# Reordering the tail and the head of each chunk in a chunked delta-rule recurrence

**Profile.** One profiled execution on the slowest core, in us unless ns is written; L12 is line 12 of the kernel. 1 busy time (PEld: TensorE's weight loads), 2 busy tenths in 40 slices (PEclk: granted clock), 3 DMA queues, 4 the chain that ended last, 5 costly groups with the idle time before them and its releaser, 6 DMA issues. The chain is left out here.

```text
span 4256.7 us, 73414 instructions
## 1 busy us (share of the span) xinstructions
PE 3482.5 (82%) x25558; PEld 2318.1 (54%) x25558; DVE 2459.5 (58%) x4659; ACT 1813.3 (43%) x3924; POOL 1738.5 (41%) x1911
## 2 busy tenths in 40 slices
PE   4788888888888888887997788888887878978787
PEld 2566666666666666666886444444453534435353
DVE  3676766666666766665555736364553527355452
ACT  3554554554545555553454524243342415234241
POOL 1566665565666656563222504141322404132240
PEclk7898888888888889888998999999999989989998
DMA  5010010110000001112224000000002000000000
GB/s 158 19 29 29 29 29 28 29 28 14 20 25 29 28 29 29 29 28 108 101 99 132 8 6 16 6 16 1 11 1 85 1 21 11 1 31 1 21 1 15
DMA packets 127510, 138.29 MB, mean 32 GB/s; under 512 B 76928, under 2 KB 106768, under 8 KB 120592
## 3 DMA queue, kind: packets, MB, share of 16 engines
q1 hardware_dynamic: 127120, 133.29, 10.2%
HBM read 92.10 MB, written 41.17 MB: 31 GB/s over the span
## 5 line engine op out<-in xcount | busy, mean ns | idle before, releaser
L1578 PE MATMUL f_mm<-f_wqkv,f_X 128*128 128x512 f32 x768 | 364.2, 620 | 92.2 <-ACT f_qk_all L1797 43.6
L1681 PE MATMUL f_mm<-f_cen,f_w 128*128 128x512 f32 x768 | 348.1, 613 | 35.1 <-ACT f_cen L1862 22.4
L901 DVE SCALAR_TENSOR_TENSOR r_conv<-r_p,r_cw,r_conv 128x256 f32<-128x256 f32 x612 | 286.3, 481 | 132.3 <-ACT r_conv L649 117.8
L1946 POOL TENSOR_TENSOR f_PR<-f_PR,f_rinv 128x1024 f32<-128x1024 f32 (+1 forms) x128 | 214.9, 1679 | 304.3 <-DVE f_rinv L2032 303.1
L1578 PEld LDWEIGHTS f_mm<-f_wqkv,f_X 128*128 128x128 f32 x768 | 143.4, 197 | 280.0 <-issue 187.0
L1922 POOL TENSOR_TENSOR f_qk_all<-f_qk_all,f_sqr_rot 128x1024 f32<-128x1024 f32 x64 | 150.3, 2349 | 333.7 <-DVE f_sqr_rot L1988 333.7
L1839 ACT ACTIVATE f_PR<-f_sim,f_nmax 128x256 f32<-128x256 f32 (+1 forms) x512 | 221.7, 445 | 142.7 <-DVE f_nmax L2014 124.0
L1681 PEld LDWEIGHTS f_mm<-f_cen,f_w 128*128 128x128 f32 x768 | 149.4, 196 | 235.7 <-issue 197.2
L435 PE MATMUL r_p<-r_xn_w,r_wa 128*128 128x256 f32 x544 | 185.2, 514 | 111.0 <-DVE r_XO L912 73.7
L678 ACT ACTIVATE r_w_rows<-r_t 128x512 f32<-128x512 f32 x256 | 140.1, 596 | 287.6 <-PE r_t L462 287.4
L1937 POOL TENSOR_TENSOR f_X<-f_x_next,f_X 128x1024 f32<-128x1024 f32 x16 | 30.3, 1895 | 542.5 <-SPq L1739 309.9
(11 more groups left out here) (230 smaller groups left out, 8791.4 us busy)
## 6 DMA issues: line engine op xcount, KB each, us to landing
g_o_in<-o_d SPq DMA_DIRECT2D x18, 1024.0 KB, 5.6
r_bt<-beta_d SPq DMA_DIRECT2D x17, 1024.0 KB, 6.8
o_d<-r_V SPq DMA_DIRECT2D x16, 1024.0 KB, 5.0
r_btk<-betak_d SPq DMA_DIRECT2D x34, 256.0 KB, 4.8
r_xn_w<-xn_d SPq DMA_DIRECT2D x18, 256.0 KB, 5.8
g_xn_in<-xn_d SPq DMA_DIRECT2D x18, 256.0 KB, 2.8
x_d<-g_x SPq DMA_DIRECT2D x17, 256.0 KB, 3.4
xf_d<-g_xf SPq DMA_DIRECT2D x17, 256.0 KB, 2.0
```

What stands on the lines that cost most here:

```text
L901: ins = dve.scalar_tensor_tensor(out=conv[:, s, :, :], in0=src[:, :, tap:tap + WT], scalar=c_w[:, cc, tap:tap + 1], in1=conv[:, s, :, :], ...
L1578: m = pe.matmul(b.ps[:, :], X[:, u, k, off:off + P], w_qkv[:, k, kind * INNER:(kind + 1) * INNER], start=(k == 0), stop=(k == KC - 1))
L1681: m = pe.matmul(b.ps[:, :], w_1[:, k, col:col + P], cen[:, u, k, :], start=(k == 0), stop=(k == KC - 1))
L1946: pool.tensor_tensor(pr, pr, ri, ALU.mult).then_inc(s["scaled"], 1)
```

**Timings so far.**

| | before |
|---|---|
| time, median of 3 runs | 4245.73 us (4243.65 to 4262.38) |
| time of the profiled execution | 4258.46 us |
| its span | 4256.7 us |
| busy PE / DVE / ACT / POOL, whole span | 82% / 58% / 43% / 41% |
| mean granted clock of TensorE | 0.899 |
| busy PE / DVE / ACT / POOL, 900 to 1300 us | 337.06 / 269.39 / 201.63 / 244.06 us of 400 us |

**Computes.**

```python
q = silu(causal_conv4(x @ Wq.T)); k = silu(causal_conv4(x @ Wk.T)) * DK**-0.5
v = silu(causal_conv4(x @ Wv.T))
a = sigmoid(x @ Wa.T + ba)            # decay, one for each head and value channel
beta = sigmoid(x @ Wb.T + bb)

def step(S, ins):                     # S: batch, head, 64, 128
    q_t, k_t, v_t, a_t, b_t = ins
    read = einsum('bhk,bhkv->bhv', k_t, S)
    err = read - v_t
    S = a_t[:, :, None, :] * S - b_t[:, :, None, None] * k_t[..., None] * err[:, :, None, :]
    o_t = einsum('bhk,bhkv->bhv', q_t, S)
    return S, o_t
```

**Patch.** The 24 projections of a window are dealt 6, 3, 3 to each of its two chunks, where they were dealt 7, 3, 3 and 7, 2, 2. The state reads and the turned reads lie in other PSUM banks, and their SBUF copies in other room. On TensorE the update of the second half of the state comes before the first state read, both reads come before both turns, the projections no longer wait for the scaled reads, and the coefficient product of sub-block 2 follows the first cross product; ScalarE's copy of it moves in the same way. There are two filling matmuls for three.

```diff
-    SLOT = ((("a", 0, GATE, 0), ("a", 1, GATE, 1), ("a", 2, GATE, 0), ("a", 3, GATE, 1),
-             ("q", 0, RAW, 0), ("k", 0, CONV, 1), ("k", 1, CONV, 0)),
-            (("q", 1, RAW, 0), ("k", 2, CONV, 1), ("k", 3, CONV, 0)),
-            (("v", 0, RAW, 0), ("q", 2, CONV, 1), ("q", 3, CONV, 0)),
-            (("a", 4, GATE, 0), ("a", 5, GATE, 1), ("a", 6, GATE, 0), ("a", 7, GATE, 1),
-             ("v", 5, RAW, 0), ("v", 1, CONV, 1), ("v", 2, CONV, 0)),
-            (("v", 3, CONV, 0), ("v", 4, CONV, 1)),
-            (("v", 6, CONV, 0), ("v", 7, CONV, 1)))
+    SLOT = ((("a", 0, GATE, 1), ("a", 1, GATE, 0), ("a", 2, GATE, 1), ("a", 3, GATE, 0), ("k", 0, CONV, 1), ("k", 1, CONV, 0)),
+            (("q", 0, RAW, 1), ("k", 2, CONV, 0), ("k", 3, CONV, 1)),
+            (("q", 1, RAW, 0), ("q", 2, CONV, 1), ("q", 3, CONV, 0)),
+            (("a", 4, GATE, 1), ("a", 5, GATE, 0), ("a", 6, GATE, 1), ("a", 7, GATE, 0), ("v", 0, CONV, 1), ("v", 1, CONV, 0)),
+            (("v", 2, RAW, 1), ("v", 3, CONV, 0), ("v", 4, CONV, 1)),
+            (("v", 5, RAW, 0), ("v", 6, CONV, 1), ("v", 7, CONV, 0)))
...
-    CONV_GROUPS = ((("k", 0), ("k", 1)), (("k", 2), ("k", 3)), (("q", 2), ("q", 3)), (("q", 0), ("q", 1), ("v", 0)),
-                   (("v", 1), ("v", 2)), (("v", 3), ("v", 4), ("v", 5)), (("v", 6), ("v", 7)), ())
+    CONV_GROUPS = ((("k", 0), ("k", 1)), (("k", 2), ("k", 3)), (("q", 2), ("q", 3)), (("q", 0), ("q", 1)),
+                   (("v", 0), ("v", 1)), (("v", 3), ("v", 4), ("v", 2)), (("v", 6), ("v", 7)), (("v", 5),))
...
-        reads = coef[:, 2:4, :, :, :].rearrange("p j n k x -> p (j n k x)")[:, 0:1024].rearrange("p (h n) -> p h n", h=2)
-        R_PS = ((G_PS[:, 0, :], G_PS[:, 1, :]), (T_PS[0][:, :], T_PS[1][:, :]))
-        XS_PS = ((P_PS[0][:, :], P_PS[1][:, :]), (G_PS[:, 0, :], G_PS[:, 1, :]))
+        room = coef[:, 2:4, :, :, :].rearrange("p j n k x -> p (j n k x)")
+        reads = ((room[:, 0:512], room[:, 512:1024]), (room[:, 1024:1536], prod[:, :, :, :].rearrange("p z c n -> p (z c n)")[:, 0:512]))
+        R_PS = ((P_PS[0][:, :], P_PS[1][:, :]), (flat(1), P_PS[0][:, :]))
+        XS_PS = ((T_PS[0][:, :], T_PS[1][:, :]), (G_PS[:, 0, :], G_PS[:, 1, :]))
@@ pe_turn_w @@
-                if j == 0 and half == 0:
-                    pe.wait_ge(read_act, at.n(3, 3, back=1))
-                elif j == 0:
-                    pe.wait_ge(read_dve, at.n(1, 1, back=1))
+                if j == 0:
+                    pe.wait_ge(xs_used, at.n(2, 1))
@@ pe_state_read, r == 1 @@
-                pe.wait_ge(kt_copied, nxt.n(2, 2))
+                pe.wait_ge(read_act, at.n(3, 2))
@@ pe_chunk @@
-            pe.wait_ge(xs_used, at.n(2, 1))
             pe_project(pe, nwin, slot)
+            pe_turn_w(pe, at, 0)
+            pe_cross(pe, at, 1)
             pe.wait_ge(xs_used, at.n(2, 2))
             pe_gq(pe, at, 2)
-            pe_turn_w(pe, at, 0)
-            pe_cross(pe, at, 1)
             pe_project(pe, nwin, slot + 1)
...
-            pe_fill(pe, 3)
+            pe_fill(pe, 2)
...
             pe_update(pe, at, (2, 3))
+            pe_update(pe, at, (4, 5, 6, 7))
             pe_state_read(pe, at, 0)
-            pe_update(pe, at, (4, 5, 6, 7))
+            pe_state_read(pe, at, 1)
             pe_turn_read(pe, at, 0)
-            pe_state_read(pe, at, 1)
             pe_turn_read(pe, at, 1)
@@ act_chunk @@
             act_project(act, nwin, slot)
-            act_coef(act, at, 2)
             act_w(act, at, 0)
             act_out(act, at, 0)
+            act_coef(act, at, 2)
             act_block_diag(act, own, at)
...
             for f in range(4):
                 act_state(act, at, f)
-            act_read(act, at, 0)
+            if at.m == 1:
+                act_silu(act, nwin, group + 3)
             for f in (4, 5):
                 act_state(act, at, f)
+            act_read(act, at, 0)
             act_read(act, at, 1)
-            act_silu(act, nwin, group + 3)
+            if at.m == 0:
+                act_silu(act, nwin, group + 3)
@@ pool_products @@
+            if j == 2:
+                pool.wait_ge(xs_done, at.n(2, 2))
@@ pool_chunk @@
+            pool_decay_w(pool, at, 1)
             pool_coef(pool, own, at, 2)
-            pool_decay_w(pool, at, 1)
@@ dve_chunk @@
-            for f in range(8):
+            for f in range(5):
                 dve_fade(dve, at, f)
             dve_conv(dve, own, nwin, group + 3, 0, 1)
+            for f in range(5, 8):
+                dve_fade(dve, at, f)
+            dve_conv(dve, own, nwin, group + 3, 1)
             for f in (6, 7):
                 dve_state(dve, at, f)
             dve_read(dve, at)
-            dve_conv(dve, own, nwin, group + 3, 1)
```

More of the change, by code:

```diff
@@ L261, in recurrence @@
     RAW_TILES = [i for i, tile in enumerate(TILES) if tile[2] == RAW]
-    K_DONE, Q_DONE, V_HALF, V_DONE = 4, 8, 12, 16
+    K_DONE, Q_DONE, V_HALF, V_DONE = 4, 8, 13, 16
     GROUP_AT = [sum(len(group) for group in CONV_GROUPS[:n]) for n in range(len(CONV_GROUPS) + 1)]
@@ L517, in pe_turn_read @@
                 for i in range(4):
-                    mm = pe.transpose(XS_PS[r][hh][:, i * P:(i + 1) * P], reads[:, hh, i * P:(i + 1) * P], id_sb[:, :])
+                    mm = pe.transpose(XS_PS[r][hh][:, i * P:(i + 1) * P], reads[r][hh][:, i * P:(i + 1) * P], id_sb[:, :])
             mm.then_inc(xs_done, 1)
@@ L700, in act_read @@
             act.wait_ge(read_done, at.n(2, r + 1))
-            act.wait_ge(xs_done, at.n(2, r + 2))
+            act.wait_ge(xs_done, at.n(2, r + 1))
             for hh in range(2 - r):
-                nc.scalar.activation(reads[:, hh, :], R_PS[r][hh], ACT.Copy).then_inc(read_act, 1)
+                nc.scalar.activation(reads[r][hh], R_PS[r][hh], ACT.Copy).then_inc(read_act, 1)
         def act_coef(act, at, j):
@@ L966, in dve_read @@
             dve.wait_ge(read_done, at.n(2, 2))
-            dve.wait_ge(xs_done, at.next().n(2, 1))
-            dve.tensor_copy(reads[:, 1, :], R_PS[1][1]).then_inc(read_dve, 1)
+            dve.wait_ge(xs_done, at.n(2, 2))
+            dve.wait_ge(gq_done, at.next().n(4, 2))
+            dve.tensor_copy(reads[1][1], R_PS[1][1]).then_inc(read_dve, 1)
         def dve_chunk(dve, own, at):
@@ L1032, in _ @@
                     pe_state_read(pe, BEFORE, r)
+                for r in range(2):
                     pe_turn_read(pe, BEFORE, r)
@@ L1043, in _ @@
                     act_silu(act, FILL, slot + slot // 3, first=True)
-                    if slot == 2:
-                        act_silu(act, FILL, 3, first=True)
+                    if slot % 3 == 2:
+                        act_silu(act, FILL, slot + slot // 3 + 1, first=True)
                 act_block_diag(act, own, BEFORE)
```

**Forecast.** It took a ring in the recurrence (state update, read, turned reads, VectorE's scaling, solves) as the bound. Near 8 us a chunk removed, less slips of about 3.2 us and some, nets about 4.5, 32 times: 145 us; 4100 us, between 4030 and 4200.

**After the run.** Change in run time: -2.7%.

The changed kernel takes 4135.5 us (median of four runs, 4117.23 to 4153.69), the one before, on the same chip, 4251.73 us (4243.65 to 4262.38). The ratio is 0.9725, with a 95% interval of 0.9675 to 0.9775: 2.75% faster.

The account below looks back on a forecast made before the run.

Parts of the forecast that it names:

- TensorE's wait for the scaled reads at the chunk's head: At each chunk's start TensorE waits for VectorE to scale the turned reads; claimed removed, about 3.5 us a chunk.
- the waits between the state reads: Waits of 1.19 and 0.89 us before a read and a turn; claimed mostly gone, 2 us.
- the pause: TensorE's wait before the projections, which start at clock 0.50; without it the clock may stay up, counted as nothing.
- The projection taken out of the first slot: One projection of seven leaves the chunk's first slot: 1.0 to 1.5 us saved, as four took 6.28 us.
- One filling matmul of three: One fill of three goes: 1.0 to 1.4 us saved, from 4.45 us for three at half clock.
- The loss between first and second turned W: Coefficient product follows the 2.00 us cross product; block-diagonal copy, SiLUs and key rows slip by about 3.2 us.
- the third tile: The third projection tile of the middle slots; claimed to add some time to what is given back, without a figure.

**Why the prediction came close in time and missed the main cause.**

The prediction was 4100 us, between 4030 and 4200, and faster; 4135.5 us were measured. The main cause of the gain is TensorE's clock in the second chunk of each window, and the prediction counted nothing for the clock. It looked at the clock only where the chunk's projections start, not behind the idle time ahead of the third turned W. That the time came close was luck.

**The main cause.** Dealing the projections 6, 3, 3 to both chunks in place of 7, 2, 2 to the second puts a third projection where TensorE had sat idle 2.35 us. Behind that idle time the granted clock had gone from 1.00 to 0.50 for 13.6 us in each of the 16 windows, so that the stretch between the third and the fourth turned W took 15.46 us for 9.30 in the first chunk. One useless matmul in the idle time, with nothing else changed, brought 15.46 down to 9.33 us and the kernel from 4265.4 to 4158.8 us. The new deal alone brought 4075.7 us, ratio 0.9568, a larger gain than the whole change with its 0.9725. So 107 of the deal's 190 us go with the clock behind that gap; the other 83 are spread over the shorter first slot, the tail and the start ahead of the loop, and were not taken apart further. The Trainium skill, "TensorE: Matmul & The Clock Gate", Part 1, puts it that "the default state is throttled, and activity releases the throttle". The run with the added matmul agrees, with 0.56 before and 1.00 with it. But once the clock had fallen, TensorE was busy 13.3 of 13.6 us at 0.50 before it came back.

**The step that failed: what is removed.** The prediction took near 8 us off each chunk, 5.5 of it from TensorE's wait for the scaled reads at the chunk's head and the waits between the state reads. The first was priced at 3.5 us, which is its longest case; its mean was 2.4 (73.7 us over 31). It did go. But from the fourth turned W to the next chunk's projections, where both kinds of wait lay, the time is 16.36 us for 16.66. The turned reads end 1.6 us later behind the fourth turned W than before (15.82 us for 14.18), so the removed wait was mostly moved. The reason is that the first read, 1.4 us, had stood in the time that VectorE needs for the last fades. With the update first, that time is idle (2.3 us a chunk), and the second read then waits 1.4 us for the copy of the first. The clock, which the prediction hoped might stay up without the pause, is at 0.50 for 5.4 us between the fourth turned W and the end of the turned reads in the mean, for 2.3 before. Putting the first read back ahead of the update in the changed kernel gave 1.2% (ratio 0.9609 for 0.9725); ScalarE's copy of the read moved back with it, so the two are not told apart.

**One tile less and one fill less.** The projection taken out of the first slot was priced at 1.0 to 1.5 us a chunk, about right: with the new deal alone the stretch from the projections to the first turned W lost 1.8 us, with the clock there at 0.87 for 0.82. One filling matmul of three was priced at 1.0 to 1.4 us from three at half clock, 4.45 us. At full clock three take 2.84 us and two 1.98, so one is 0.9 us; taking it out shortened its stretch by 0.7 us and the kernel by 24.7 us (4075.7 to 4051.1), 0.8 us a chunk.

**What is given back.** The loss between first and second turned W, foreseen as 3.2 us for the coefficient product and its copy behind the cross product, and something for the third tile, was 4.2 us, by the mechanism named: ScalarE waits 2.14 us for the moved product and all that follows slips. Moving the product back cut the stretch by 3.7 us; the third tile's share, in the kernel with the new deal alone, is 0.5 us. As the first turned W then comes 1.8 us later and the tail grows, the kernel gained about 1% by it, from ratio 0.9725 to 0.9621.

**The sum.** Of the predicted 4.5 us a chunk, 145 us in all, about 2 were waits removed less what is given back, the rest the shorter slot and the fill. That balance in fact loses: with the new deal and two fills but without the reordering the kernel took 4051.1 us, ratio 0.9504, so the reordering costs 2.3%, 2.5 us a chunk. The deal (4.3%) and the fill (0.65%) carry the gain. The time came out near the forecast because a gain that was left out, the clock's, made up for one that was not there. Moving back the product and putting back the read each gave about 1%; the two together were not tried, nor which of the banks could stay.

**What to carry to other kernels.**

Look at the granted clock by stretches of a few microseconds before pricing a removed wait: an idle time of TensorE of 2.35 us cost 6 us in the stretch behind it, and a dummy matmul in it tells, in one run, whether filling it helps. Price what is taken out at the clock of the place it is taken from, and a wait by its mean, not by its longest case. An operation moved off a wait is only a gain if nothing useful stood in that wait; and a copy that nobody needs yet should not stand ahead of needed ones on an engine that works in order: here ScalarE stood idle 2.14 us for such a copy's product, and the next turned W came 3.7 us later.

**What the hardware showed that was not expected.**

The clock fell behind an idle time of just 2.35 us and stayed at 0.50 for 13.6 us although TensorE was busy nearly throughout (13.3 of 13.6 us in the window shown), in all 16 windows. With a matmul of 1.12 us in the same gap, and 1.29 us of it left idle, it did not fall there in any: the stretch from the third to the fourth turned W took 9.3 us everywhere, for 15.46. One extra matmul a window was worth 6.7 us. An idle time of about that length does not always do it: in the changed kernel TensorE idles 2.3 us a chunk ahead of the second half's update, and the clock fell between the fourth turned W and the end of the turned reads in 24 of 32 chunks. What decides it is not shown.
